# Attention with a key mask: the mask of the last 512 keys added by GpSimd instead of TensorE, heads in batch order

**Profile.** The page is one execution under the profiler, slowest core; times in us unless marked ns, Lnnn a source line. Parts: engine busy times, 40 slices in busy tenths (PEclk is TensorE's granted clock), DMA queues, the critical chain, the costliest instruction groups (busy, mean ns, idle before and its releaser), DMA issues. The chain is left out here.

```text
span 4748.1 us, 102193 instructions
## 1 busy us (share of the span) xinstructions
PE 4441.4 (94%) x34800; PEld 3260.0 (69%) x34800; DVE 2779.3 (59%) x7276; ACT 2660.4 (56%) x3791; POOL 1958.8 (41%) x1813
## 2 busy tenths in 40 slices
PE   6886999999999999999999998899999996899998
PEld 5674888888888888888888886555555553444443
DVE  5763777777777777777777775322122223644443
ACT  2333888888888888888888886211111110221221
POOL 2322666666666666666666665100000001222220
PEclk9887999999999999999999998899999998999999
DMA  5778877777777877777877774311010003000000
GB/s 165 215 224 272 284 245 260 246 261 249 257 257 249 262 243 262 245 262 244 262 246 259 247 259 161 95 27 27 18 27 22 22 9 138 18 27 18 27 18 18
DMA packets 273154, 788.57 MB, mean 166 GB/s; under 512 B 85488, under 2 KB 135152, under 8 KB 198512
## 3 DMA queue, kind: packets, MB, share of 16 engines
q1 hardware_dynamic: 248976, 756.61, 48.2%
q10 hardware_dynamic: 23904, 27.66, 2.0%
HBM read 695.72 MB, written 88.47 MB: 165 GB/s over the span
## 5 line engine op out<-in xcount | busy, mean ns | idle before, releaser
L631 POOL TENSOR_TENSOR b_low<-b_probs 128x512 f16<-128x512 f32 x1536 | 1581.3, 1040 | 937.4 <-ACT b_probs L713 924.9
L640 DVE CUSTOM_DVE_ANT_0 b_scores<-b_s_bank,b_scores 128x512 f32<-128x512 f32 x2048 | 1410.2, 689 | 588.2 <-PE b_s_bank L803 512.2
L713 ACT ACTIVATE b_probs<-b_t_bank 128x512 f32<-128x512 f32 x2048 | 1213.6, 593 | 319.7 <-PE b_t_bank L797 319.6
L706 ACT ACTIVATE b_scores<-b_scores,b_shift 128x1024 f32<-128x1024 f32 x1024 | 1168.6, 1141 | 19.4 <-DVE b_lifted L645 19.4
L795 PE MATMUL b_s_bank<-b_kst,b_qst 128*128 128x512 f32 x2046 | 988.7, 483 | 23.5 <-DMA b_mask<-mask 12.1
L797 PE MATMUL b_t_bank<-b_ident,b_scores 128*128 128x128 f32 x6144 | 1003.1, 272 | 0.0
L797 PEld LDWEIGHTS b_t_bank<-b_ident,b_scores 128*128 128x128 f32 x6144 | 798.0, 140 | 143.7 <-issue 0.5
L783 PE MATMUL b_o_bank<-b_vh,b_probs 128*128 128x99 bf16 x8192 | 890.7, 208 | 1.3 <-POOL b_low L631 1.3
L784 PE MATMUL b_o_bank<-b_vh,b_low 128*128 128x66 bf16 x8192 | 862.5, 193 | 0.0
L803 PE MATMUL b_s_bank<-b_mask,b_mask_diag 128*128 128x512 fp8e4 x2046 | 779.4, 381 | 0.0
L783 PEld LDWEIGHTS b_o_bank<-b_vh,b_probs 128*128 128x128 bf16 x8192 | 711.9, 97 | 1.7 <-POOL b_low L631 1.7
(11 more groups left out here) (198 smaller groups left out, 4088.2 us busy)
## 6 DMA issues: line engine op xcount, KB each, us to landing
b_scores<-in_fside SPq DMA_DIRECT2D x512, 1024.0 KB, 5.2
b_qst<-q SPq DMA_DIRECT2D x128, 256.0 KB, 8.4
b_kst<-k SPq DMA_DIRECT2D x128, 256.0 KB, 9.0
q<-a_parts SPq DMA_DIRECT2D x32, 512.0 KB, 3.7
k<-a_parts SPq DMA_DIRECT2D x32, 512.0 KB, 10.5
v<-a_v_out ACTq DMA_DIRECT2D x8, 1584.0 KB, 17.9
b_vh<-v SPq DMA_DIRECT2D x32, 396.0 KB, 12.6
xada<-a_xada SPq DMA_DIRECT2D x8, 1024.0 KB, 14.1
```

The costliest lines, as they stand in the source:

```text
L631: pool.tensor_tensor(low[par][:, c, :], probs[par][:, c, :], top[par][:, c, :], ALU.subtract).then_inc(pool_low, 1)
L640: dve.tensor_tensor_reduce(scores[w][:, cols], s_bank[c % SB][:, :], scores[w][:, cols], -1.0, 3.0e38, ALU.add, ALU.min, chunk_min[w % 2][ ...
L706: act.activation(scores[w][:, cols], scores[w][:, cols], ACT.Exp, bias=shift[w][:, 0:1], scale=-1.0).then_inc(exp_done, 1)
L713: act.activation(probs[w % 2][:, c, :], t_bank[c][:, :], ACT.Copy).then_inc(copied, 1)
```

**Old kernel.**

| what | value |
|---|---|
| time, median of 3 | 4746.26 us (4741.47 to 4752.88) |
| profiled execution, time and span | 4749.88 us, 4748.1 us |
| mean granted TensorE clock | 0.973 of full |
| busy, TensorE / VectorE / ScalarE / GpSimd | 94 / 59 / 56 / 41% of the span |
| mask matmuls of attention, first and last start | 440.8 and 2932.5 us |
| TensorE waiting on the mask load | 12.1 us |
| VectorE cast of the mask in projection | 8 x 4426 ns, 128x8192 bytes to fp8 |
| VectorE waiting on mask data before them | 80.1 us |
| DMA share and rate, 1000 to 2000 us | 0.76, 254 GB/s |

**Computes.**

```python
q = (x @ Wq + bq).reshape(B, S, N_HEAD, HEAD_DIM).transpose(0, 2, 1, 3)
k = (x @ Wk + bk).reshape(B, S, N_HEAD, HEAD_DIM).transpose(0, 2, 1, 3)
v = (x @ Wv + bv).reshape(B, S, N_HEAD, HEAD_DIM).transpose(0, 2, 1, 3)
scores = jnp.einsum('bhqd,bhkd->bhqk', q / math.sqrt(HEAD_DIM), k)
scores = scores + attention_bias
scores = jnp.where(src_mask, -jnp.inf, scores.astype(jnp.float32))
probs = jax.nn.softmax(scores, axis=-1).astype(v.dtype)
ctx = jnp.einsum('bhqk,bhkd->bhqd', probs, v)
```

**Patch.** Of each tile's four chunks, the last no longer gets a mask matmul on TensorE. The projection phase writes that part of the mask as bf16 numbers, 0 or -1e30, and the other three quarters as fp8. In attention GpSimd adds it to the last 512 columns of the bias tile, five tiles ahead of the low halves that it makes, and VectorE waits for that sum before it scores the last chunk. Its loop is unrolled. The heads of batch 0 all go before those of batch 1, with one batch's mask in SBUF; that of batch 1 is loaded in four groups during the last head of batch 0. The context's layout in DRAM follows the new order.

```diff
             def turn_mask(n):
                 wait_apart(dve, mask_loaded, n * 16 + 16, dve_gate)
-                wait_apart(dve, mask_stored, n * 16 + 16, dve_gate)
-                dve.tensor_copy(mask8[:, :, :], mask_in[:, :, :], saturate=False).then_inc(mask_turned, 1)
+                wait_apart(dve, mask_stored, n * 32 + 32, dve_gate)
+                dve.tensor_copy(mask8[:, :, :], mask_in[:, :, 0:S - BANK], saturate=False).then_inc(mask_turned, 1)
+                dve.tensor_scalar(mask_add[:, :, :], mask_in[:, :, S - BANK:S], MASKED, None, ALU.mult
+                                  ).then_inc(mask_turned, 1)
...
 PV_LAG = 12
+MASK_AHEAD = 5
...
-        mask = [sb(f"b_mask{b}", [P, NQ, S], F8) for b in range(B)]
+        mask = sb("b_mask", [P, NQ, LAST], F8)
+        mask_add = sb("b_mask_add", [P, NQ, BANK], BF16)
...
+        def load_mask(queue, b, q0, q1, loaded):
+            queue.dma_start(mask[:, q0:q1, :].bitcast(BF16), mask_rows[b][:, q0:q1, :]).then_inc(loaded, 16)
+            queue.dma_start(mask_add[:, q0:q1, :], mask_add_rows[b][:, q0:q1, :]).then_inc(loaded, 16)
...
-            load_head(sp, 0, 0)
-            sp.dma_start(mask[0][:, 0:1, :].bitcast(BF16), mask_rows[0][:, 0:1, :]).then_inc(first_mask, 16)
+            load_head(sp, 0, 0, 0)
+            load_mask(sp, 0, 0, 1, first_mask)
             for w in range(U):
                 sp.dma_start(scores[w][:, :], bias_tiles[w]).then_inc(bias_loaded[w], 16)
-            sp.dma_start(mask[0][:, 1:U, :].bitcast(BF16), mask_rows[0][:, 1:U, :]).then_inc(group_mask, 16)
+            load_mask(sp, 0, 1, U, group_mask[0])
             for w in range(U, RING):
                 sp.dma_start(scores[w][:, :], bias_tiles[w]).then_inc(bias_loaded[w], 16)
-            sp.dma_start(mask[0][:, U:, :].bitcast(BF16), mask_rows[0][:, U:, :]).then_inc(mask_loaded[0], 16)
-            sp.dma_start(mask[1][:, :, :].bitcast(BF16), mask_rows[1]).then_inc(mask_loaded[1], 16)
+            for g in range(1, NG):
+                load_mask(sp, 0, g * U, (g + 1) * U, group_mask[g])
...
+            def head(b, h, side, first=False, last=False, batch_ends=False):
+                hd = b * H + h
                 for q in range(NQ):
-                    ahead = q + RING
-                    source = row + ahead if ahead < NQ else (b_next * H + h_next) * NQ + (ahead - NQ)
-                    if not last or ahead < NQ:
+                    if not last or q + RING < NQ:
                         wait_apart(sp, transposed, (hd * NQ + q + 1) * NCK, sp_gate)
-                        sp.dma_start(scores[q % RING][:, :], bias_tiles[source]).then_inc(bias_loaded[q % RING], 16)
+                        sp.dma_start(scores[q % RING][:, :], bias_tiles[hd * NQ + q + RING]
+                                     ).then_inc(bias_loaded[q % RING], 16)
                     if q == 1 and not last:
                         if not first:
                             wait_apart(sp, pv_done, hd * PER_HEAD, sp_gate)
-                        load_head(sp, h_next, b_next)
+                        load_head(sp, *((b + 1, 0) if batch_ends else (b, h + 1)), 1 - side)
+                    if batch_ends and q % U == U - 1:
+                        wait_apart(sp, masked, hd * NQ + q + 1, sp_gate)
+                        load_mask(sp, b + 1, q + 1 - U, q + 1, group_mask[q // U])
                     if q % U == U - 1 and not (first and q == U - 1):
                         store(hd * NG + (q // U - 1), (q // U + 1) % 2)
-            head(0, 0, True, False)
-            head(0, 1, False, False)
-            with sp.Fori(1, H - 1) as h:
-                for b in range(B):
-                    head(h, b, False, False)
-            head(H - 1, 0, False, False)
-            head(H - 1, 1, False, True)
+            for b in range(B):
+                head(b, 0, 0, first=b == 0)
+                head(b, 1, 1)
+                with sp.Fori(1, H // 2 - 1) as pair:
+                    for side in range(2):
+                        head(b, pair * 2 + side, side)
+                head(b, H - 2, 0)
+                head(b, H - 1, 1, last=b == B - 1, batch_ends=b < B - 1)
...
-            with pool.Fori(0, TILES // 2) as n:
-                for par in range(2):
-                    for c in range(1, NCK):
-                        pool.wait_ge(copied, n * (2 * NCK) + (par * NCK + c + 1))
-                        pool.tensor_tensor(low[par][:, c, :], probs[par][:, c, :], top[par][:, c, :], ALU.subtract
-                                           ).then_inc(pool_low, 1)
+            def add_mask(t):
+                q, b, w = t % NQ, t // (H * NQ), t % RING
+                if t == 0:
+                    pool.wait_ge(first_mask, 32)
+                if t // NQ % H == 0 and (q % U == 0 and t or t == 1):
+                    pool.wait_ge(group_mask[q // U], 32 * (b + 1))
+                pool.wait_ge(bias_loaded[w], (t // RING + 1) * 16)
+                pool.tensor_tensor(scores[w][:, LAST:S], scores[w][:, LAST:S], mask_add[:, q, :], ALU.add
+                                   ).then_inc(masked, 1)
+            for t in range(MASK_AHEAD):
+                add_mask(t)
+            for t in range(TILES):
+                if t + MASK_AHEAD < TILES:
+                    add_mask(t + MASK_AHEAD)
+                for c in range(1, NCK):
+                    pool.wait_ge(copied, t * NCK + c + 1)
+                    pool.tensor_tensor(low[t % 2][:, c, :], probs[t % 2][:, c, :], top[t % 2][:, c, :], ALU.subtract
+                                       ).then_inc(pool_low, 1)
         @block.vector
         def _(dve):
             def score(t, w, c):
                 cols = slice(c * BANK, (c + 1) * BANK)
+                if c == NCK - 1:
+                    dve.wait_ge(masked, t + 1)
                 wait_apart(dve, qk_done, t * NCK + c + 1, dve_gate)
                 dve.tensor_tensor_reduce(scores[w][:, cols], s_bank[c % SB][:, :], scores[w][:, cols], -1.0, 3.0e38,
...
             def scores_ahead(h, i):
-                r = i + SB
-                b, q, c = r // PER_HEAD % B, r // NCK % NQ, r % NCK
+                x = h * PAIR + i + SB
+                hd, q, c = x // PER_HEAD, x // NCK % NQ, x % NCK
+                b, side = hd // H, hd % 2
                 if q == 0 and c == 0:
-                    pe.wait_ge(head_loaded[b], (h + r // PAIR + 1) * (16 * HEAD_DMAS))
-                if isinstance(h, int) and h == 0:
-                    if r == NCK:
-                        pe.wait_ge(group_mask, 16)
-                    if r == U * NCK:
-                        pe.wait_ge(mask_loaded[0], 16)
-                    if r == PER_HEAD:
-                        pe.wait_ge(mask_loaded[1], 16)
-                pe.wait_ge(scored, h * PAIR + i + 1)
-                return s_bank[r % SB], qst[b][:, bass.ts(q, P)], kst[b][:, bass.ts(c, BANK)], \
-                    mask[b][:, q, bass.ts(c, BANK)]
+                    pe.wait_ge(head_loaded[side], (hd // 2 + 1) * (16 * HEAD_DMAS))
+                if hd % H == 0 and c == 0 and (q % U == 0 or x == NCK):
+                    pe.wait_ge(group_mask[q // U], 32 * (b + 1))
+                pe.wait_ge(scored, x + 1 - SB)
+                return s_bank[c % SB], qst[side][:, bass.ts(q, P)], kst[side][:, bass.ts(c, BANK)], \
+                    mask[:, q, bass.ts(c, BANK)] if c < NCK - 1 else None
...
                     s_out, q_in, k_in, m_in = scores_ahead(h, i)
-                    pe.matmul(s_out[:, :], q_in, k_in, start=True, stop=False)
+                    last_score = pe.matmul(s_out[:, :], q_in, k_in, start=True, stop=m_in is None)
...
                 if scoring:
-                    pe.matmul(s_out[:, :], mask_diag[:, :], m_in, start=False, stop=True).then_inc(qk_done, 1)
+                    if m_in is not None:
+                        last_score = pe.matmul(s_out[:, :], mask_diag[:, :], m_in, start=False, stop=True)
+                    last_score.then_inc(qk_done, 1)
...
-    ctx_tiles = ctx_dram.rearrange("(h b c) p (s d) -> b c s p h d", b=B, h=H, s=NS)
+    ctx_tiles = ctx_dram.rearrange("(b h c) p (s d) -> b c s p h d", b=B, h=H, s=NS)
```

More of the change, by code:

```diff
@@ L100, in make_identity, with project_phase @@
                        pattern=[[-1, P]], channel_multiplier=1).then_inc(s_ident, 1)
-def project_phase(nc, S, B, io, xada_dram, q2_dram, k2_dram, v_dram, mask8_dram):
+def project_phase(nc, S, B, io, xada_dram, q2_dram, k2_dram, v_dram, mask8_dram, mask_add_dram):
     NC = S // CH
@@ L117, in project_phase @@
     mask8_tiles = mask8_dram.rearrange("(n s p) k -> n p s k", s=NS, p=P)
+    mask_add_tiles = mask_add_dram.rearrange("(n s p) k -> n p s k", s=NS, p=P)
     with ExitStack() as ctx:
@@ L153, in project_phase @@
         mask_in = sb("a_mask_in", [P, NS, S], U8)
-        mask8 = sb("a_mask8", [P, NS, S], F8)
+        mask8 = sb("a_mask8", [P, NS, S - BANK], F8)
+        mask_add = sb("a_mask_add", [P, NS, BANK], BF16)
```

(49 more changed lines are left out.)

**Outcome.** Change in run time: -0.45%.

The changed kernel takes 4726.81 us (median of 5 runs, 4722.41 to 4730.8) against 4749.56 us before: ratio 0.9955, 95% interval 0.9941 to 0.9968. It is faster by 0.45%, 23 us, where 106 us were forecast (from 4746 to 4640 us); 4726.81 lies above the forecast range, which ended at 4710.

The account below looks back on a forecast made before the run. The prediction took TensorE as the bound in attention, before and after the change. From 4746 us, 113 and 5 were taken off and 8 and 4 added, giving 4640 us, range 4605 to 4710.

Parts of the forecast that it names:

- TensorE would then need 4.62 us, still above the other three: Attention, per tile: TensorE falls from 4.84 us, staying above VectorE's 3.75, ScalarE's 4.25 and GpSimd's 3.08 before its added sum.
- The price of the matmul: Attention: a mask matmul holds TensorE's stream for 0.22 us, so removing one a tile saves 113 us over 512 tiles.
- the claim that delays are absorbed: Attention: GpSimd's 1.2 us sum fits its waiting gap; products use its output five steps later, so short delays cost nothing.
- The small terms: Outside the steady tiles: first mask loads -5 us, projection stage +8 us, mask reload at the batch's end +4 us.
- The reload of the mask between the batches: At the batch's end: reloading the mask beside score-bias loads adds 4 us.
- The first mask wait: Before attention settles: mask loads shrink from 8.4 MB to 5.2, taking about 5 us off the 12.1 us wait.
- The rival, a slower kernel by a GpSimd at 1.73 us a sum: Attention: sums waiting on bias loads make GpSimd the bound, some 5.0 us a tile, about 4830 us; slower given 0.08.

**Why the prediction was wrong in size.**

The forecast took TensorE as the bound in attention, priced the removed matmul at the 0.22 us it holds in TensorE's stream, and multiplied by 512 tiles: 113 us, with 4640 us as the time. The kernel went from 4749.56 to 4726.81 us, 23 us faster. The direction was right, the size was not.

**The step that failed is "TensorE would then need 4.62 us, still above the other three".** It compared busy sums of engines, and no engine's sum was the limit. TensorE and VectorE hand each other two score banks in PSUM: q-k matmul, mask matmul at the step's end, VectorE's scoring (0.69 us and 0.08 for the minimum), and only then the q-k matmul two chunks on. Before the change VectorE was done 0.12 us before TensorE came to the bank (median), and the hand-over itself takes 0.05 of that, so some 0.07 us were free. The shorter step brings TensorE there 0.22 us sooner, and it waits. The step of chunk 3, the last of a tile and the one without a mask matmul, fell from 1.186 to 0.970 us, and that of the next tile's chunk 0 rose from 1.192 to 1.336. This is the main cause of the small gain: two thirds of the saving, 0.144 of 0.216 us a tile or 74 us over 512 tiles, were spent in the following step, and 0.072 us came out. The other steps took back 0.016 us of that, and attention as a whole gained 0.054 us a tile.

What shows it: with VectorE's scoring shortened by leaving out half the columns (424 in place of 687 ns in three of four chunks) and the sums of GpSimd taken out, the changed kernel took 4614.43 us, where with full scoring and no sums it took 4715.99. The turn of the banks with VectorE is thus worth 101.6 us in the changed kernel; in the kernel before the same shortening gave 4711.38 us, some 38 us. The change made 64 us of it new. (The kernel before, measured beside each of these runs, took 4747.37 to 4749.32 us, so they compare within some 2 us.) A second pair of runs leaves the scoring whole and gives VectorE each chunk's scores earlier, by moving the mask matmuls ahead of the transposes: then the change is worth 87.4 us (4793.96 to 4706.57), against 23 with the mask matmuls at the end. VectorE was not short of time on average (771 of 1000 us busy): its order and the two banks made it late. Between the scorings of chunks 1 and 2 it makes a low half (0.69 us), and in three tiles of four the three run without a gap. Moving the mask matmul of chunk 2 alone ahead of the transposes brought 4721.37 us, 5 us and near the noise, since VectorE then was still held by the scoring of chunk 1 and that low half. No run gave TensorE a third bank or moved the low half, so which of the two would free the gain stays open.

The Trainium skill, "PSUM — Partial Sum Buffer", section "PSUM bank collisions raise a hardware error", has it that two engines may not access one bank in the same partitions at the same time and that such accesses are to be guarded by semaphores, bank by bank. No run here lets them overlap. By that rule the guard on each bank can't simply be dropped, and the wait stands at each turn of it; the trace agrees as far as it goes, with the late weight loads 0.05 us behind VectorE's last read.

**The price of the matmul was too high by a seventh.** With shortened scoring in both kernels and no sums, the change is worth 97.0 us (4711.38 to 4614.43), 0.189 us a tile and not 0.22; the changed kernel's four steps then add up to 4.58 us a tile. About 0.03 us a tile is lost with no wait in the profile (chunk 0's step took 1.225 us, against 1.193 in the kernel before with the same scoring): the 512-column mask matmul had run while the weights of the next transpose and of the next q-k matmul were loaded, and without it the q-k matmul follows the transpose by 0.06 us and not 0.03. That these loads are the cause is argued from the rows; no run isolates it. The Trainium skill, "TensorE: Matmul & The Clock Gate", section "Architectural detail: the array is 16× 32×32, not 1× 128×128", says that TensorE's queue can pull weight loads ahead of matmuls in flight. The trace agrees: a mask matmul runs from 1502.82 to its modelled end at 1503.20 us, and the two loads start at 1502.82 and 1503.04.

**GpSimd: the cost was right, the claim that delays are absorbed was not quite.** The sum was put at 1.2 us and took 1.168. The Trainium skill, "GPSIMD Engine Reference", section "Elementwise — side-by-side cycle accounting", gives 4497 ns for a float32 sum of 2048 elements, and the 2048-column float32 subtraction of the kernel before took 4512. But the sum for a tile five ahead stands in GpSimd's queue before the low halves of this one, and waits for its bias load, 122 us in all. With full scoring the sums and their waits cost 11 us at the medians (4726.81 to 4715.99 without them, near the noise). With shortened scoring they cost 44.3 us (4658.74 to 4614.43), and TensorE waited 39.4 us for low halves. So it is a second limit, mostly hidden by the first.

Put together: 97 us for the matmul, less 64 us of new bank wait, less 11 us of GpSimd, is 22 us. That this meets the measured 23 is no check, as the three are differences of the same few times and must add up to it; what checks the 64 us apart from them is the 0.144 us a tile read from the steps, of which 0.03 stay when the wait is gone, and the other 0.11 are 58 us over 512 tiles.

**The small terms.** The projection was expected to cost 8 us more; attention's first q-k matmul started at 434.0 us against 436.9, so no cost shows (other runs of the two kernels had it between 433.5 and 439.2). The reload of the mask between the batches was put at 4 us; in the 300 us around it TensorE did 250 steps where the stretches beside it had 251 and 249, about one step. The first mask wait fell from 12.1 to 7.6 us. Together they are too small to matter.

**The rival, a slower kernel by a GpSimd at 1.73 us a sum,** didn't come: a sum took 1.168 us, and from 1400 to 1680 us TensorE's steps didn't change by a hundredth when the sums went.

**What to carry to other kernels.**

Before pricing an instruction taken from a saturated engine, find the hand-over that comes right behind it and measure its margin: the time between the partner's release and this engine's next use. Where the saving is larger than the margin (here 0.22 against 0.07 us once the hand-over is taken off), about the margin is all that comes out, whatever the busy sums say; a busy share of 99% doesn't prove the engine is the bound, as here a wait of 0.13 us lay under the time counted for the matmul ahead of it. The distance between the starts of successive steps shows it. And when the first limit goes, look for the next in a queue that does someone else's urgent work behind a wait.

**What the runs showed of the hardware.**

- An early place for the mask matmul, right behind the q-k matmul, costs about 0.045 us a step with no wait for another engine (1.235 for 1.19 us); the kernel before became 45 us slower by it (4793.96 for 4748.70). In the rows of that run the weight load of the q-k matmul takes 0.22 us for 0.19 and the matmul starts 0.06 us behind the transpose: this would fit a long matmul at the end of a step hiding weight loads. That this is the cause, or the whole of the 0.045, was not shown.
- From the end of VectorE's read of the minimum to the weight load of a TensorE that was waiting for it, 0.05 us passed (190 of 208 hand-overs within 0.06).
- The custom VectorE scoring takes 424 ns for 256 columns and 687 for 512, so by a straight line through the two some 160 ns don't depend on the columns (an estimate).
- GpSimd's sum of float32 and bf16 took 1152 to 1194 ns in all 512 instances, beside a VectorE that was 77% busy: no contention shows.
